# State-space output computed by channels in paired 64-column matmuls, and new instruction orders, in an eight-core, two-layer sequence kernel

## The diff under test

The output of the state-space scan is made with channels on partitions. `y` replaces `yi` and `yx`: eight matmuls of x*dt (64 stationary columns, one head) against E, after eight of the state against `fromstart`, all accumulated in one bank, even heads on partitions 0 to 63 and odd heads on 64 to 127. `fromstart` is C times the decay since the tile's start; that decay comes from a second scan of the same spread data, and the product with C is made on GpSimd. `ds` computes two 64x256 blocks in place of one 128x512. z is computed by channels, x is turned once per half (`xturn`) for the skip term, and the gate writes straight into the operand of `wout`, so `turned` falls away. The squares are taken by channels, folded from four to one by two additions on GpSimd, and summed by matmuls with a column of ones (`squares`). All four engines get new step lists; of these only TensorE's is shown.

```diff
--- before.py
+++ after.py
     "pe": [
-        ("k", 0), ("v", 0), ("q", 0), ("out", 0), ("k", 1), ("v", 1), ("q", 1), ("tr", 0), ("out", 1), ("up0", 0, 0),
-        ("up0", 0, 1), ("up0", 0, 2), ("up0", 0, 3), ("restsum", 0), ("branch", 0), ("up0", 0, 4), ("up0", 0, 5),
-        ("tr", 1), ("down0", 0), ("up0", 1, 0), ("up0", 1, 1), ("up0", 1, 2), ("up0", 1, 3), ("up0", 1, 4),
-        ("up0", 1, 5), ("hs", 0), ("down0", 1), ("join", 0), ("small", 0), ("z", 0), ("bc", 0, 0), ("bc", 0, 1),
-        ("hs", 1), ("bc", 0, 2), ("z", 1), ("decays", 0), ("spread", 0), ("small", 1), ("bc", 1, 0), ("z", 2),
-        ("pairs", 0), ("z", 3), ("spread", 1), ("bc", 1, 1), ("decays", 1), ("ds", 0), ("pairs", 1), ("yi", 0),
-        ("fc1", 0), ("bc", 1, 2), ("spread", 2), ("yx", 1), ("fc1", 1), ("yi", 1), ("turned", 0), ("fc1", 2),
-        ("fc1", 3), ("pairs", 2), ("fc1", 4), ("ds", 1), ("spread", 3), ("turned", 1), ("fc1", 5), ("fc1", 6),
-        ("pairs", 3), ("yx", 2), ("ds", 2), ("fc1", 7), ("wout", 0), ("yi", 2), ("fc2", 0), ("yx", 3), ("yi", 3),
-        ("turned", 2), ("fc2", 1), ("turned", 3), ("tq", 0), ("restsum", 1), ("wout", 1), ("branch", 1),
-        ("up1", 0, 0), ("up1", 0, 1), ("up1", 0, 2), ("up1", 0, 3), ("tq", 1), ("up1", 0, 4), ("up1", 0, 5),
-        ("up1", 1, 0), ("up1", 1, 1), ("up1", 1, 2), ("down1", 0), ("up1", 1, 3), ("up1", 1, 4), ("down1", 1),
-        ("up1", 1, 5), ("down1", 2), ("down1", 3), ("join", 1),
+        ("k", 0), ("v", 0), ("q", 0), ("k", 1), ("out", 0), ("v", 1), ("q", 1), ("tr", 0), ("out", 1), ("up0", 0, 0),
+        ("up0", 0, 1), ("up0", 0, 2), ("up0", 0, 3), ("tr", 1), ("up0", 0, 4), ("up0", 0, 5), ("up0", 1, 0),
+        ("restsum", 0), ("up0", 1, 1), ("branch", 0), ("up0", 1, 2), ("down0", 0), ("up0", 1, 3), ("up0", 1, 4),
+        ("up0", 1, 5), ("hs", 0), ("down0", 1), ("small", 0), ("bc", 0, 0), ("bc", 0, 1), ("z", 0, 0), ("hs", 1),
+        ("bc", 0, 2), ("z", 0, 1), ("decays", 0), ("spread", 0), ("small", 1), ("xturn", 0), ("pairs", 0),
+        ("bc", 1, 0), ("xturn", 1), ("spread", 1), ("bc", 1, 1), ("bc", 1, 2), ("decays", 1), ("pairs", 1),
+        ("z", 1, 0), ("ds", 0), ("z", 1, 1), ("y", 0), ("spread", 2), ("y", 1), ("pairs", 2), ("fc1", 0), ("ds", 1),
+        ("fc1", 1), ("fc1", 2), ("fc1", 3), ("fc1", 4), ("y", 2), ("spread", 3), ("fc1", 5), ("join", 0), ("fc1", 6),
+        ("pairs", 3), ("ds", 2), ("fc1", 7), ("wout", 0), ("squares", 0), ("fc2", 0), ("y", 3), ("fc2", 1), ("tq", 0),
+        ("squares", 1), ("wout", 1), ("up1", 0, 0), ("restsum", 1), ("up1", 0, 1), ("branch", 1), ("up1", 0, 2),
+        ("up1", 0, 3), ("tq", 1), ("up1", 0, 4), ("up1", 0, 5), ("up1", 1, 0), ("up1", 1, 1), ("up1", 1, 2),
+        ("down1", 0), ("up1", 1, 3), ("up1", 1, 4), ("down1", 1), ("up1", 1, 5), ("down1", 2), ("down1", 3),
+        ("join", 1),
     ],
...
-        zs = sb("zs", [P, NT, DI])
+        zs = sb("zs", [P, KI, S])
...
+        yy = sb("yy", [P, NT, KI, P])
+        firsts = sb("firsts", [P, 2, GH, P])
...
+        xx = hat[:].rearrange("p i (g m d) -> p i g m d", g=NG, m=2)
...
+        fromstart = hh_space.rearrange("p (c j t) -> p c j t", c=NT - 1, j=GH)
+        xturned = hl_space[:, 0:NG * S].rearrange("p (g s) -> p g s", g=NG)
+        sqs = hl_space[:, NG * S:].rearrange("p (c t) -> p c t", c=NT)
...
                 n = TPH * NH
-                for w, mask in enumerate((upto, allone, after)):
-                    last = mm(dst[:, w * n:(w + 1) * n], mask[:], av, start=True, stop=True)
+                first_token = ident[:, 0:1].to_broadcast([P, P])
+                for w, mask in enumerate((allone[:], after[:], first_token)):
+                    last = mm(dst[:, w * n:(w + 1) * n], mask, av, start=True, stop=True)
                 ready(last, f"cum{h}")
 
...
-            def within(c):
-
-                dst = fill(f"yi{c}")
+            def output(c):
+
+                dst = fill(f"y{c}")
+
+                def head(h):
+                    part = slice(h % 2 * HD, h % 2 * HD + HD)
+                    return dst[part, h // 2 * P:(h // 2 + 1) * P]
+
+                if c:
+                    pe.wait_ge(st_done, c)
+                    pe.wait_ge(cf_done, c)
+                    for h in range(NH):
+                        mm(head(h), st[:, (c - 1) % 2, h // GH, h % GH, :], fromstart[:, c - 1, h % GH, :], start=h < 2,
+                           stop=False, skip_group_check=True)
                 pe.wait_ge(xdt_done, c + 1)
                 pe.wait_ge(W_done, (c + 1) * NG)
                 for h in range(NH):
-                    last = mm(dst[:, h * HD:(h + 1) * HD], E[:, c, h, :], xdt[:, c % 2, h, :], start=True, stop=True)
-                ready(last, f"yi{c}")
-
-            def across(c):
-
-                dst = fill(f"yx{c}")
-                pe.wait_ge(st_done, c)
-                pe.wait_ge(bc_done, 3 * (c // TPH + 1))
-                d4 = dst[:].rearrange("p (g j d) -> p g j d", g=NG, j=GH)
-                for j in range(GH):
-                    last = mm(d4[:, :, j, :], bc32[:, 1 + j, tile_tokens(c)], st[:, (c - 1) % 2, :, j, :], start=j == 0,
-                              stop=j == GH - 1, skip_group_check=True)
-                ready(last, f"yx{c}")
+                    last = mm(head(h), xdt[:, c % 2, h, :], E[:, c, h, :], start=not c and h < 2, stop=True,
+                              skip_group_check=True)
+                ready(last, f"y{c}")
 
             def state(c):
 
                 dst = fill(f"ds{c}")
                 pe.wait_ge(xw_done, c + 1)
-                ready(mm(dst[:], xbn[:, c, DXB:2 * DXB], xw.rearrange("p h d -> p (h d)"), start=True, stop=True),
-                      f"ds{c}")
+                for g in range(NG):
+                    part, heads = slice(g * HD, (g + 1) * HD), slice(g * GH * HD, (g + 1) * GH * HD)
+                    last = mm(dst[part, heads], bn[:, c, g * HD:(g + 1) * HD],
+                              xw.rearrange("p h d -> p (h d)")[:, heads], start=True, stop=True)
+                ready(last, f"ds{c}")
+
+            def x_turn(h):
+                dst = fill(f"xturn{h}")
+                pe.wait_ge(xbn_done, TPH * (h + 1))
+                for j, i in enumerate(tiles(h)):
+                    for g in range(NG):
+                        at = (j * NG + g) * P
+                        last = nc.tensor.transpose(dst[:, at:at + P], xx[:, i, g].rearrange("p m d -> p (m d)"), ident[:])
+                ready(last, f"xturn{h}")
+
+            def square_sums(h):
+                dst = fill(f"squares{h}")
+                pe.wait_ge(sqs_done, TPH * (h + 1))
+                for j, i in enumerate(tiles(h)):
+                    last = mm(dst[:, j:j + 1], sqs[:, i, :], allone[:, 0:1], start=True, stop=True)
+                ready(last, f"squares{h}")
...
-            def gate(c):
-                dst = fill(f"z{c}")
-                pe.wait_ge(hsl_done, c // TPH + 1)
-                if c == 0:
+            def gate(h, q):
+                dst = fill(f"z{h}_{q}")
+                pe.wait_ge(hsl_done, h + 1)
+                if h == 0:
                     pe.wait_ge(lo_done["wz"], 1)
-                ready(token_tile(dst[:], c, hsh, hsl, "wz", 0, DI), f"z{c}")
-
-            def turned(c):
-                dst = fill(f"turned{c}")
-                pe.wait_ge(yg_done, c + 1)
-                for k in range(KI):
-                    last = nc.tensor.transpose(dst[:, k * P:(k + 1) * P], yy[:, c, k * P:(k + 1) * P], ident[:])
-                ready(last, f"turned{c}")
+                ready(channel_tiles(dst, [("wz", (2 * q + j) * P) for j in range(2)], hsh, hsl, tokens(h)), f"z{h}_{q}")
 
...
-                pe.wait_ge(ygt_done, (h + 1) * TPH)
+                pe.wait_ge(yg_done, (h + 1) * TPH)
                 ready(token_rows32(dst, tiles(h), ygt, "wout", lambda k: None), f"wout{h}")
...
-                    nc.scalar.activation(xbn[:, i, :], src[:, 0:2 * DXB], ACT.Copy, scale=1 / WS).then_inc(xbn_done, 1)
+                    twice_over = src[:, 0:DXB].rearrange("p (g m d) -> p g m d", g=NG, m=1).to_broadcast([P, NG, 2, HD])
+                    nc.scalar.activation(xx[:, i], twice_over, ACT.Copy, scale=1 / WS)
+                    nc.scalar.activation(bn[:, i, :], src[:, DXB:2 * DXB], ACT.Copy, scale=1 / WS).then_inc(xbn_done, 1)
...
             def decays(h):
                 src = filled(act, f"cum{h}")
-                nc.scalar.activation(decs[:, h].rearrange("p w c h -> p (w c h)"), src[:, 0:3 * TPH * NH],
-                                     ACT.Exp).then_inc(decs_done, 1)
+                n = TPH * NH
+                if h:
+                    act.wait_ge(F_done, NG)
+                for g in range(NG):
+                    part = slice(g * HD, (g + 1) * HD)
+                    own = src[part, 2 * n:3 * n].rearrange("p (c g j) -> p c g j", c=TPH, g=NG)[:, :, g, :]
+                    c0 = 0 if h else 1
```

(164 more changed lines are left out.)

52 lines of the change are left out of this document (25 added, 27 removed), and 66 rows, old and new, of the table STEPS.

## What the kernel has to compute

```python
z, xb, Bp, Cp, dt = jnp.split(hs @ W_in, splits, axis=-1)     # 512, 128, 128, 512, 8 channels
xh = jnp.repeat(xb.reshape(B, L, 2, 64), 4, axis=2)           # 2 groups of x for 8 heads
Bh = jnp.repeat(Bp.reshape(B, L, 2, 64), 4, axis=2)
Ch = Cp.reshape(B, L, 8, 64)
dt = jax.nn.softplus(dt + dt_bias); dA = jnp.exp(dt * -jnp.exp(A_log))
# per token: state = state * dA + (dt * x) B^T;  y = state C
y = jnp.swapaxes(ys, 0, 1) + D[None, None, :, None] * xh
yg = y.reshape(B, L, 512) * jax.nn.silu(z)
yn = yg * jax.lax.rsqrt(jnp.mean(yg * yg, -1, keepdims=True) + EPS) * norm_w
attn = yn @ W_out
mlp = gelu(hs @ fc1_w + fc1_b) @ fc2_w + fc2_b
return attn + mlp + residual
```

## Where the time went without the edit

| | before |
|---|---|
| time of the three runs | 144.42, 161.29, 161.29 us |
| time that goes with the profiled state | 144.42 us |
| profiled execution, span of the slowest core | 141.1 us |
| spans of all eight cores | 139.5 to 141.1 us |
| PE / PEld busy | 120.2 us (85%) / 93.3 us (66%) |
| DVE / ACT / POOL busy | 100.9 us (72%) / 92.6 us (66%) / 57.5 us (41%) |

### One profiled run, no edit

The page is one execution under the profiler, slowest core; times in us unless marked ns, Lnnn a source line. Parts: engine busy times, 40 slices in busy tenths (PEclk is TensorE's granted clock), DMA queues, the critical chain, the costliest instruction groups (busy, mean ns, idle before and its releaser), DMA issues.

```text
span 141.1 us, 2534 instructions; the slowest of 8 cores (139.5 to 141.1 us)
## 1 busy us (share of the span) xinstructions
PE 120.2 (85%) x876; PEld 93.3 (66%) x876; DVE 100.9 (72%) x217; ACT 92.6 (66%) x166; POOL 57.5 (41%) x108
## 2 busy tenths in 40 slices
PE   6595958987995599999999999999999999699610
PEld 4384836877784377847578545579899988588400
DVE  0359668939889665969969769799965037499960
ACT  3444687897769559956996989663915502967341
POOL 7200120077168338720299424100067603357681
PEclk9999996899999999999999999999999999999996
DMA  4999999991000000000297000000000000000022
GB/s 110 199 311 325 314 331 216 298 315 52 0 7 0 5 5 2 0 0 0 78 331 225 2 0 0 7 0 0 0 5 0 0 0 5 0 2 0 0 84 74
DMA packets 3983, 11.65 MB, mean 83 GB/s; under 512 B 512, under 2 KB 2048, under 8 KB 3584
## 3 DMA queue, kind: packets, MB, share of 16 engines
q1 hardware_dynamic: 3968, 11.44, 26.7%
HBM read 10.92 MB, written 0.52 MB: 81 GB/s over the span
## 4 chain that ended last, share of the span: by engine, by line
PE 62%; ACT 9%; DMA 7%; DVE 7%; POOL 4%; issue 4%; SPq 4%; POOLq 0%; DVEq 0%
PE bank L427 37%; DMA stage_a<-in_up0b 7%; PE bank L478 7%; PE bank L605 5%; PE bank L596 3%; PE bank L615 2%; PE bank L623 2%; PE bank L587 2%; DVE hsl L910 1%; ACT xn L793 1%; SPq L369 1%; ACT ffn_w L710 1%; PE bank L644 1%; POOL rs_ffn L1207 1%; ACT hat L799 1%
## 5 line engine op out<-in xcount | busy, mean ns | idle before, releaser
L1221 POOL TENSOR_TENSOR hl<-h,hh 128x256 f16<-128x256 f32 x20 | 16.3, 823 | 12.1 <-ACT hh L784 12.1
L768 ACT ACTIVATE sg<-bank,cols 128x256 f32<-128x256 f32 x20 | 9.3, 470 | 7.5 <-PE bank L427 7.4
L427 PE MATMUL bank<-th,ffn_w 128*128 128x256 f16 x60 | 12.3, 284 | 1.7 <-issue 1.3
L999 DVE SCALAR_TENSOR_TENSOR h<-bank,cols,sg 128x256 f32<-128x256 f32 (+1 forms) x24 | 11.1, 478 | 3.6 <-ACT sg L768 3.5
L1295 POOL TENSOR_TENSOR yy<-yy,zs 128x512 f32<-128x512 f32 x4 | 5.4, 1344 | 15.2 <-DVE yy L1133 15.2
L427 PE MATMUL bank<-tl,ffn_w 128*128 128x256 f16 x44 | 10.9, 279 | 0.0
L427 PE MATMUL bank<-fc_hi,ffn_w 128*128 128x256 f16 x64 | 10.8, 272 | 0.0
L427 PE MATMUL bank<-th,up_hi 128*128 128x256 f16 x44 | 9.9, 273 | 0.2 <-DVE tl L910 0.2
L427 PE MATMUL bank<-tl,up_hi 128*128 128x256 f16 x44 | 9.9, 273 | 0.0
L427 PE MATMUL bank<-early,attn_w 128*128 128x256 f16 x72 | 8.2, 273 | 1.7 <-DVE early L910 1.7
L1203 POOL TENSOR_SCALAR ve_attn<-mv_attn 128x2 f32<-128x2 f32 x2 | 0.5, 234 | 22.4 <-DVE mv_attn L958 22.4
(11 more groups left out here) (209 smaller groups left out, 372.1 us busy)
## 6 DMA issues: line engine op xcount, KB each, us to landing
stage_c<-in_dn SPq DMA_DIRECT2D x2, 768.0 KB, 10.9
stage_a<-in_up SPq DMA_DIRECT2D x1, 1408.0 KB, 7.7
stage_b<-in_fc SPq DMA_DIRECT2D x1, 1024.0 KB, 18.6
stage_a<-in_fc SPq DMA_DIRECT2D x1, 1024.0 KB, 7.7
stage_a<-in_up0b SPq DMA_DIRECT2D x1, 896.0 KB, 10.2
decay<-in_wssm SPq DMA_DIRECT2D x1, 776.0 KB, 14.1
early<-in_xt SPq DMA_DIRECT2D x2, 256.0 KB, 5.4
stage_a<-in_up0a SPq DMA_DIRECT2D x1, 512.0 KB, 7.0
```

Source lines behind the costliest of these rows:

```text
L427: op = mm(dst, left, right, start=first and n == 0, stop=last and n == len(pairs) - 1, skip_group_check=True)
L768: nc.scalar.activation(sg[:, q % 3, :], src[:, 0:HT], ACT.Silu, scale=scale[:, 2 * p:2 * p + 1]).then_inc(f["sg"], 1)
L999: v.scalar_tensor_tensor(out=h32[p0:P, q % 3, :], in0=src[p0:P, c0:c0 + HT], scalar=scale[p0:P, t:t + 1], in1=sg[p0:P, q % 3, :], op0=ALU. ...
L1221: g.tensor_tensor(hl[:, p, tokens(h)], h32[:, q % 3, :], hh[:, p, tokens(h)], ALU.subtract).then_inc(f["hl"], 1)
```

## Expected

TensorE was taken to bound the state-space stage. From 144.4 us, 4.8 saved on TensorE, 2.5 of new waits and 1 gained early gave 141.1 us; predicted 141.0 us, range 137.0 to 145.5.

## On the chip

New time over old: 1.0494, so slower.

The changed kernel is slower: the runs of before beside it took 144.42 to 144.82 us, those of the changed kernel 150.92 to 152.23 us, a ratio of 1.0494 with a 95% interval of 1.0449 to 1.0539. (Executions in which one die's clock was lower, 161 to 162 us for both kernels here, are left out of all times.) On a kernel of 144.4 us the ratio is a loss of 7.1 us; the forecast was a gain of 3.4 us. The times of the experiments are given as ratios to the kernel before on the same chip, and in microseconds on this 144.4 us, where the changed kernel stands at 151.5 us. Their 95% intervals are 0.45 to 0.85% wide to each side, 0.7 to 1.2 us.

The account below looks back on a forecast made before the run.

Parts of the forecast that it names:

- early orders: Step lists before 48 us: 1.5 us more low-part products against an emptied queue and other idle time, counted as 1 us gained.
- The TensorE saving: State-space stage: column halves run in pairs, so output products, state additions and turns fall from 13.9 to 9.1 us.
- The first step that failed: State-space stage: VectorE's added work takes back part of the gain as 2 to 3 us of new TensorE waits.
- GpSimd's 6 us more "find room": GpSimd's added work, put at 6 us, was claimed to fit in its time; the sum has no term for it.
- net 3.1 us: VectorE: six more scans, 7.2 us, less six dropped passes, 4.1 us, with about 1.5 us free in ten.
- the emptied queue at the branch: TensorE before 48 us: 1.15 us lost there, set against extra low-part products because the first branch comes later.
- The rival: State-space stage: column halves do not pair, TensorE gains 2.5 us of work, about 148 us; slower by over 2%: 0.12.

## Review

### Why the prediction was wrong

**Main cause.** The change shortened the work of the engine that was the limit and lengthened that of the two that work beside it, and it came with early orders that lose time by themselves. Of the 7.1 us lost, the new step lists up to the end of the first feed-forward block cost 2.8 us: so much came back when the old ones were put into the changed kernel, and so much was lost when the new ones alone were put into the kernel before. The stage from the second half's first state-space product (`small`) to the end of the last output product (`wout`) went from 58.2 to 60.8 us. TensorE has 2.1 us less to do in it, but where it never stood idle before it now does for 4.7 us. The second scans on VectorE and the new GpSimd operations (product with C, folds of the squares) cause more than half of it: without the scans the stage took 58.2 us and the kernel 2.7 us less, without the GpSimd work 57.7 us and 4.3 us less, without both 56.4 to 57.4 us and 3.8 us less, and without both and with the old early lists 55.6 to 56.0 us, and the kernel 142.6 us against 144.4 before. About 2 us of idle time is left in the stage with either cut and with both; what causes it was not looked for. A later start of the stage, by 1.6 us, is not explained either.

Forecast (3.4 us gained) and result (7.1 us lost) lie 10.5 us apart. The stage was to get about 2.3 us shorter and got 2.6 longer, the early part was to gain 1 us and lost 2.8, and the 1.6 us were not foreseen.

**The TensorE saving was right in kind and too large by 0.8 us.** The step said that even and odd heads on the two column halves would run at once, for 4.8 us less. A record of `y` took 59 ns, one of `yi` 108 ns, so they do. The products of the output, the additions to the state and the turns went from 14.3 to 10.3 us, 4.0 us less: `y` took 6.7 us where 6.1 was reckoned, and the additions to the state 1.8 where it was 1.3. The Trainium skill (TensorE: Matmul & The Clock Gate, Part 3 on packing small matmuls) says that matmuls that use different column tiles of the array run concurrently; the 59 ns agree with that.

**The first step that failed: that VectorE would give back only 2 to 3 us of TensorE's saving.** TensorE stood idle for 4.7 us. The scans' 7.2 us and the 4.1 us dropped were sized well, but only these were counted. VectorE's busy time in the stage grew from 44.2 to 53.7 us, not by 3.1 but by 9.4 us. Between 90 and 100 us it was busy for 10.00 of 10 us, and the chain of waits ran mostly along it. TensorE waited 1.8 us in all for VectorE's differences of fc1, up to 1.43 us at once.

**The step that GpSimd's 6 us more "find room" was wrong, in size and in kind.** The product with C and the folds took 13.6 us, and GpSimd's busy time in the stage went from 21.4 to 38.0 us. There was idle time for it, but the operations are not free to their neighbours: the state's products on VectorE went from 418 to 900 ns and the differences of fc1 from 698 to 1013 ns, 4.4 us together (4 x 0.482 + 8 x 0.315). Low parts of weights in the stage account for 2.4 us more (four of 128x512 went from 685 to 951 ns, one of 128x2048 from 2284 to 3124 ns, one of 128x768 from 950 to 1476 ns). This stretch is larger than the net 3.1 us that were counted. GpSimd's own new product took 1666 ns where its product of x and dt, of the same shape, took 1174 ns. With the product and the folds cut to 8 elements, the state's products were back at 420 ns and the kernel 4.3 us faster. The Trainium skill (SBUF — State Buffer, SBUF: two separate sides) states a mechanism: VectorE and GpSimd share one pair of ports as an exclusive lock, and a VectorE operation with two SBUF inputs contends for it with a GpSimd operation that reads SBUF. The rows agree: all the stretched kinds have two inputs in SBUF, while the scans, with one input in PSUM, took 1201 to 1208 ns in both kernels, and the addition to the state, also with one input in PSUM, 418 ns in both. Of the state's four products the three that began while a GpSimd operation was under way took 0.73, 0.95 and 1.49 us, and the one with none beside it 0.42 us. The fc1 differences still took 946 ns without the product and the folds, so most of their stretch comes from other GpSimd operations that the new order puts beside them. How the 4.3 us divide between this stretch and the waits for GpSimd's results themselves was not separated.

**The early orders were counted as a gain of 1 us and cost 2.8.** The prediction weighed the emptied queue at the branch (1.15 us) against 1.5 us of extra low-part products. The idle time at the branch did go, but it was not what mattered. The down product of the first half (`down0`) now stands behind three more up products and came 2.5 us later. Only 20 records of up products were left behind it to cover its norm, where there were 44, and TensorE stood idle for 4.53 us instead of 1.72. Its granted clock over 40 to 60 us was then 0.83 or 0.91 on all cores, against 1.00 with the old lists. With the new lists alone the turn behind that norm came 2.2 us later than before (medians), with the clock at 1.00 until the idle time; the work between it and the next half's turn, part of it at the lower level, took 10.8 us instead of 10.1. What that work would have taken at the full clock stays open.

**The rival was the wrong one.** The strongest way to a slower kernel was given as column halves that do not pair, 148 us. The time came out above it, by VectorE and GpSimd and the early orders, with the pairing intact. Of the later start of the stage, 1.6 us are not explained by the lists: with the old ones 1.0 us lies between the second half's turn and its `small`, where TensorE waits 0.6 us for the step sizes and 0.2 us for the normed input; ScalarE has one more copy of x and B per tile. No run took that apart.

### What to carry to other kernels

When an engine that is full is relieved, look at the next one's busy time in that same stage, and add to it not only the new operations but what they do to its neighbours: here VectorE had 24% free and its work grew three times as much as was counted. Before work is given to GpSimd, look for VectorE operations with two SBUF inputs beside it: here those took up to three and a half times as long (0.42 to 1.49 us). New step lists should be timed alone, since here they cost 2% with no change of the computation. When a product is moved ahead in a list, count what is left behind to cover the wait that it used to cover: here it was 20 records for a wait that needed more than 44.

### What the runs showed of the hardware

GpSimd operations on as few as 8 elements a partition were not always short: the first additions of the cut folds took 872 ns each on average, the longest 2.25 us beside VectorE's low part of the fc1 weights (3.13 us), while the whole 256-element addition took 0.72 us at its shortest. The inverse root of 2 elements took 1.78 us beside VectorE's low part of `wz` and 0.71 us alone. A gap of 4.53 us on TensorE came with the fall to the lower clock level (0.50, 23 records begun in 5 us against 48) on all eight cores of every run that had it; one of 1.72 us did not, in any run.
